# Loads split at the stage seams, experts written out, and attention outputs kept on chip for the projection behind them

## The chip, the core and the metric

One NeuronCore of a Trainium2 chip runs the whole program. The metric is device time in microseconds. The kernel before takes 4740.44 us, the median of three runs (4737.78 to 4746.09). The profile is of one further execution.

## What is computed

Two layers over 4096 tokens of width 256, in float32. The part that matters here:

```python
xn = _layernorm(x)
x = x + _L0_attn_ref(xn, ...) + _L0_ffn_ref(xn, ...)     # linear attention with its feed-forward; eight experts
xn = _layernorm(x)
x = x + _L1_attn_ref(xn, ...) + _L1_ffn_ref(xn, ...)     # causal latent attention; window layers

# _L0_ffn_ref: the two best of 8 experts, each with weight 1
mask = jax.nn.one_hot(top_k_indices, E).sum(axis=-2)
out = jnp.einsum('bse,ehd,bsd->bsh', mask, expert_w, hidden_states) + jnp.einsum('bse,eh->bsh', mask, expert_b)

# _L1_attn_ref, its end: softmax attention of 16 heads of width 16, then
out = out.transpose(0, 2, 1, 3).reshape(b, s, E)
return out @ wo + bo

# _L1_ffn_ref: twice a layer of windowed attention (8 heads of 64, windows of 128) and a gated feed-forward
x = x + o @ wo
h = layernorm(shift_token(x)) * lg + lb
a, g = jnp.split(h @ w1 + b1, 2, axis=-1)
x = x + (a * gelu(g)) @ w2 + b2
```

## The kernel before

Tokens are handled in 32 tiles of 128 rows (`NT`), four to a group (`SUB`), eight groups (`NG`). Each stage is a function with its own `Frame`: it allocates its tiles and semaphores, writes one program for each engine, and closes with a barrier of all engines. Between stages data goes through memory (`xnT_d`, `res_d`, `qk_d`, `o_d`, `sum_d`, `mid_d` and so on). All loads and stores are issued by SyncE (SP), in the order of its program; an SP wait holds back all that stands behind it. Stages run in this order: `setup`, `linear_attention_keys`, `linear_attention_queries`, `experts`, `feed_forward_0`, `latent_projections`, `latent_attention`, `latent_output`, then twice `window_attention` and `feed_forward_1`.

**`experts` (L827).** SP loads `xnT` and `xin` of group 0, the router's weights, all expert weights in one load of 2 MB, and the expert biases `be`. TensorE and VectorE wait for all of these (`weights` at 64). A hardware loop runs over pairs of groups. In each group TensorE computes router logits `rp` (L965), then for each tile four banks `ep` of two experts (L974). Behind tile 0 it turns the mask (`mp`, L981), waits for ScalarE's copy `maskT` (L953), and multiplies it with `be` into `bp` (L985, L988). VectorE ranks the logits (L912 to L930), starts `acc` with `bp + xin` (L938), and adds each expert's product scaled by its mask (L946); every step waits for the one before.

**`latent_attention` (L1815).** For each of 16 heads SP loads stacks `qs`, `ks`, `kd` of 96 rows from six sources of 16 rows each (L1911 to L1913), and values `vs`, `vf`. Head 0 and head 1 are issued at once. TensorE first scans score maxima of head 0, in 60 steps ahead (L2104 to L2138), bound to VectorE's reads (L1997); the maxima come back through `turn` and `load_maxima` (L1923) in two halves of the tiles. Then scores, exponents and products of all heads run, each with the scan of the next head beside it. Outputs gather in `ao`; after the last one, all 4 MB are stored to `o_d` (L1940).

**`latent_output` (L2219).** `o`, `x1`, `wo`, `bo` are loaded; a loop over groups loads the next `o` and `x1`. Per tile TensorE turns `o` (L2303), ScalarE copies `oT` (L2291), TensorE multiplies with `wo` (L2317), GpSimd makes `xb = x1 + bo` (L2272), VectorE adds (L2284), and SP stores the group.

**`window_attention` (L2339).** SP issues rows of tile 0, all of `wqkv` (1.5 MB), `scales`, rows of tiles 1 to 3, `wo`. TensorE and GpSimd wait for all three weights (`weights` at 48), then step through a written-out order of tiles: turn the tile (L2727), project q, k, v (L2733), and so on.

**`feed_forward_1` (L2854).** SP's `load(g)` fetches `h` (the shifted rows), `x` and in the last layer `more`, all on one semaphore; nine loads of weights share another. VectorE's statistics (L3000) wait for the first, and TensorE, ScalarE, VectorE and GpSimd for the second, GpSimd before its first `zg` (L2974). GpSimd runs four `zg`, then four `zb` (L2979), then `xb` (L2984, L2989). TensorE turns `zb` (L3089) and multiplies with `w1` (L3099, L3105, L3113) and `w2` (L3123).

## Time and profile before

| | |
|---|---|
| median of three runs | 4740.44 us |
| the profiled execution | 4734.84 us, its span 4733.1 us |
| TensorE busy | 4223.2 us, 89% |
| ScalarE, GpSimd, VectorE busy | 57%, 51%, 51% |
| mean granted TensorE clock | 0.939 |
| moved by DMA | 237.46 MB, mean 50 GB/s |

| stage | first issue or operation, us |
|---|---|
| `experts` | 326.1 |
| `feed_forward_0` | 645.6 |
| `latent_attention` | 1067.0 |
| `latent_output` | 3093.6 |
| `window_attention`, first | 3163.0 |
| `feed_forward_1`, first | 3664.1 |
| `window_attention`, second | 3948.1 |
| `feed_forward_1`, second | 4447.8 |

Times in rows are microseconds from the start of the span. PE is TensorE, DVE VectorE, ACT ScalarE, POOL GpSimd, SPq the queue of SyncE; L965 is a line of the kernel before. A row of the timeline merges like instructions that follow each other. A float32 matmul appears as two instructions. The granted clock is 1.00 at 2.4 GHz and 0.50 at 1.2 GHz.

### The profile page before, as it was taken

The numbers are of one execution on the slowest core, as the hardware profiler recorded it, in microseconds if no ns is written. First come the engines' busy times: TensorE is split into PE (matmuls) and PEld (weight loads), VectorE is DVE, ScalarE is ACT, GpSimd is POOL, SyncE is SP. The second block draws the span as 40 slices with busy tenths as digits, with TensorE's granted clock in tenths as the row PEclk, the third lists the DMA queues.
The fourth block names the chain that finished last, engine by engine and source line by source line (L and its number), as shares of the span: only waits on it lengthen the run. The fifth ranks groups of instructions, "written<-read, shape, count | busy, mean of one in ns | idle before, by whom it ended". The sixth has DMA issues, their size and how long they took to land. (4 is left out here: it accounts for less than half of the span.)

```text
span 4733.1 us, 94828 instructions
## 1 busy us (share of the span) xinstructions
PE 4223.2 (89%) x35142; PEld 2644.1 (56%) x35142; DVE 2403.0 (51%) x6842; ACT 2687.7 (57%) x4701; POOL 2428.2 (51%) x2035
## 2 busy tenths in 40 slices
PE   7869989785999999999999999859998897999699
PEld 5534446441666666666666666536665454666455
...
DMA packets 293308, 237.46 MB, mean 50 GB/s; under 512 B 105704, under 2 KB 277000, under 8 KB 289544
## 3 DMA queue, kind: packets, MB, share of 16 engines
...
## 5 line engine op out<-in xcount | busy, mean ns | idle before, releaser
L1980 POOL TENSOR_TENSOR mla_low<-mla_prob 128x896 bf16<-128x896 f32 (+2 forms) x1152 | 1700.3, 1506 | 214.3 <-ACT mla_prob L2086 189.9
L2086 ACT ACTIVATE mla_prob<-mla_scores 128x1024 f32<-128x1024 f32 (+2 forms) x1152 | 1095.0, 956 | 274.1 <-PE mla_scores L2157 216.8
L1997 DVE CUSTOM_DVE_ANT_0 mla_larger<-mla_mx,mla_above 128x512 f32<-128x512 f32 (+1 forms) x1152 | 718.2, 632 | 869.9 <-PE mla_mx L2120 787.1
L2179 PE MATMUL mla_op<-mla_vs,mla_prob 128*128 128x49 bf16 x7104 | 660.2, 187 | 47.8 <-DMA mla_kd<-kd_d 24.5
L2076 ACT ACTIVATE mla_above<-mla_md 128x512 f32<-128x512 f32 x1024 | 610.9, 597 | 150.4 <-PE mla_md L2110 61.3
L2157 PE MATMUL mla_scores<-mla_qs,mla_ks 99*128 99x512 bf16 (+3 forms) x2304 | 678.4, 369 | 6.0 <-ACT mla_prob L2086 6.0
L2181 PE MATMUL mla_op<-mla_vs,mla_low 128*128 128x49 bf16 x7104 | 649.6, 185 | 0.0
L2179 PEld LDWEIGHTS mla_op<-mla_vs,mla_prob 128*128 128x128 bf16 x7104 | 541.0, 98 | 159.4 <-POOL mla_low L1980 34.8
L2181 PEld LDWEIGHTS mla_op<-mla_vs,mla_low 128*128 128x128 bf16 x7104 | 472.6, 98 | 198.5 <-issue 5.5
L2508 POOL TENSOR_TENSOR win_rn<-win_ssm,win_half 128x16 f32<-128x16 f32 x64 | 186.4, 2913 | 677.3 <-DVE win_ssm L2534 677.3
L2120 PE MATMUL mla_mx<-mla_ks,mla_qs 96*128 96x512 bf16 (+1 forms) x1152 | 412.0, 377 | 62.4 <-DVE mla_mpart L2006 35.5
L2104 PE MATMUL mla_md<-mla_kd,mla_qs 96*128 96x512 bf16 (+1 forms) x1152 | 418.7, 375 | 37.4 <-DMA mla_kd<-kd_d 36.3
L2176 PE MATMUL mla_op<-mla_vf,mla_prob 128*128 128x17 f32 x2688 | 446.3, 267 | 0.0
L2176 PEld LDWEIGHTS mla_op<-mla_vf,mla_prob 128*128 128x128 f32 x2688 | 378.5, 195 | 0.0
L2733 PE MATMUL win_qkv<-win_wqkv,win_hT 128*128 128x512 f32 x768 | 370.8, 606 | 6.4 <-ACT win_hT L2647 3.6
L2685 ACT ACTIVATE win_prob<-win_sc,win_bias,win_rq 128x256 f32<-128x256 f32 x512 | 281.9, 563 | 32.7 <-DVE win_bias L2598 32.7
L2120 PEld LDWEIGHTS mla_mx<-mla_ks,mla_qs 96*128 96x128 bf16 x1152 | 109.9, 98 | 318.3 <-DVE mla_mpart L1997 152.3
L974 PE MATMUL moe_ep<-moe_we,moe_xnT 128*128 128x512 f32 x512 | 249.4, 644 | 9.8 <-DVE moe_acc L946 9.8
L2157 PEld LDWEIGHTS mla_scores<-mla_qs,mla_ks 99*128 99x128 bf16 x2304 | 232.9, 127 | 30.2 <-ACT mla_prob L2086 9.4
L3023 DVE SCALAR_TENSOR_TENSOR ff_hid<-ff_up,ff_b1c,ff_gate 128x512 f32<-128x512 f32 x96 | 71.9, 749 | 293.2 <-PE ff_up L3105 260.1
L2589 DVE CUSTOM_DVE_ANT_0 win_sc<-win_sc,win_mask 128x256 f32<-128x256 f32 x512 | 201.5, 456 | 34.2 <-PE win_sc L2789 34.2
L2693 ACT ACTIVATE win_probT<-win_sc 128x512 f32<-128x512 f32 x256 | 146.8, 599 | 117.7 <-PE win_sc L2800 117.7
...
## 6 DMA issues: line engine op xcount, KB each, us to landing
...
```

Source lines behind the costliest of these rows:

```text
L1980: nc.gpsimd.tensor_tensor(low[:, n % RING, 0:w], x, high(x), ALU.subtract).then_inc(low_done, 1)
L1997: last = nc.vector.tensor_tensor_reduce(larger[:, at:at + w], mx[:, at:at + w], above[:, k % 2, at:at + w], 1.0, -3e38, ALU.add, ALU.max, ...
L2076: nc.scalar.activation(above[:, k % 2, :], md[:, :], ACT.Relu).then_inc(above_done, 1)
L2086: nc.scalar.activation(prob[:, n % RING, 0:width(n)], score_banks[n % 2][:, 0:width(n)], ACT.Exp, scale=float(HD1) ** -0.5).then_inc(p_don ...
L2104: last = nc.tensor.matmul(md[:, at:at + w], qs[0:DEPTH, h % 2, P * i:P * i + P], kd[0:DEPTH, h % 2, HALF_GROUP * g:HALF_GROUP * g + w], st ...
L2120: last = nc.tensor.matmul(mx[:, at:at + w], qs[0:DEPTH, h % 2, P * i:P * i + P], keys, start=True, stop=True)
L2157: last = nc.tensor.matmul(score_banks[n % 2][:, col:col + w], ks[0:FULL, h % 2, P * k:P * k + P], qs[0:FULL, h % 2, GROUP * c + q0:GROUP * ...
L2176: last = nc.tensor.matmul(o[:, 0:VW], prob[:, n % RING, col + x:col + x + P], vf[:, h % 2, k, :], start=False, stop=False, skip_group_chec ...
L2179: nc.tensor.matmul(o, high(prob[:, n % RING, col + x:col + x + P]), vs[:, h % 2, k, :], start=n == first_of[c] and j == 0 and x == 0, stop ...
L2181: last = nc.tensor.matmul(o, low[:, n % RING, col + x:col + x + P], vs[:, h % 2, k, :], start=False, stop=n == last_of[c] and j == 1, skip ...
L2685: nc.scalar.activation(prob[:, g, k, :], sc[:, 2 * g + e, 2 * P * j:2 * P * j + 2 * P], ACT.Exp, bias=bias[:, g, k:k + 1], scale=rq[:, t % ...
L2733: last = nc.tensor.matmul(qkv[:, b, :], hT[:, c, :], wqkv[:, c, INNER * b:INNER * b + INNER], start=c == 0, stop=c == DC - 1)
```

## The change

- `experts`: the expert weights come in four loads, each issued when the one before has landed. TensorE and VectorE start when the router's tables, `xnT`, `xin` and `be` of the first group are there. The hardware loop is gone: all eight groups are written out. The router of group g+1 runs in tile 1 of group g, its ranking and mask between the sums of tiles 1 to 3, its biases behind tile 3. `bp` and `acc`'s start are handled in halves of two tiles (512 columns). `mask` has two buffers.
- `latent_attention`: head 0's stacks are loaded in two halves of the columns, the first half of all 18 first. Head 1 waits until both are in. Loads of `wo`, `bo` and all 4 MB of `x1` are issued behind the first `load_maxima`. `ao` is a tile of an outer frame, and the store to `o_d` is gone.
- `latent_output`: no loads. Three buffers for `tr`, `yp` and `oT` instead of two, two tiles turned ahead, `bo` added to `x1` in place, all `y` in one tile.
- `window_attention`: `wqkv` in three column blocks, each with its semaphore and with a tile's rows between; GpSimd waits for `scales` only, TensorE for each block and for `wo` where it first uses them.
- `feed_forward_1`: `h` and `x` have semaphores of their own; weights are waited for in three parts (`norms`, `weights`, `late_weights`); `w2`, `b2r` and `x` are issued last. GpSimd alternates `zg` and `zb`.

The core of the diff:

```diff
+            def load(g):
+                if not live(g):
+                    return
+                u = g % 2
+                if g >= 2:
+                    sp.wait_ge(ep_done, BANKS * SUB * (g - 1))
+                sp.dma_start(xnT[:, u, :, :], xnTg[g]).then_inc(turned_in[u], 16)
+                if g >= 2:
+                    sp.wait_ge(start_done, 2 * (g - 2) + 2)
+                sp.dma_start(xin[:, u, :, :], xg[g]).then_inc(loaded[u], 16)
+
+            sp.dma_start(wr[:, :, :], rows(router_wT)).then_inc(router, 16)
+            sp.dma_start(br[:, :], spread(router_b)).then_inc(router, 16)
+            load(0)
+            sp.dma_start(be[:, :], expert_b).then_inc(router, 16)
+            wes = expert_wT.rearrange("(c p) e h -> p c e h", p=P)
+            for b in range(BANKS):
+                sp.dma_start(we[:, :, 2 * b:2 * b + 2, :], wes[:, :, 2 * b:2 * b + 2, :]).then_inc(weights, 16)
+                sp.wait_ge(weights, 16 * b + 16)
+            load(1)
+            for g in range(NG):
+                load(g + 2)
+                sp.wait_ge(acc_done, E0 * SUB * (g + 1))
+                sp.dma_start(rg[g], acc[:, g % 2, :, :]).then_inc(stored[g % 2], 16)
...
+                sp.wait_ge(stored[u], 16 * (NG // 2))
...
+            def begin(g):
+                if not live(g):
+                    return
+                dve.wait_ge(loaded[g % 2], 16 * (g // 2) + 16)
+                if g >= 2:
+                    dve.wait_ge(stored[g % 2], 16 * (g // 2))
+                for h in range(2):
+                    dve.wait_ge(bp_done, 2 * g + h + 1)
+                    nc.vector.tensor_tensor(acc[:, g % 2, 2 * h:2 * h + 2, :], bp[:, h, :].rearrange("p (s d) -> p s d", d=D),
+                                            xin[:, g % 2, 2 * h:2 * h + 2, :], ALU.add).then_inc(start_done, 1)
+
+            def accumulate(g, s):
+                if not live(g):
+                    return
+                t = SUB * g + s
+                dve.wait_ge(start_done, 2 * g + s // 2 + 1)
+                if s == 0:
...
+                for e in range(E0):
+                    if e % 2 == 0:
+                        dve.wait_ge(ep_done, BANKS * t + e // 2 + 1)
+                    else:
+                        dve.wait_ge(acc_done, E0 * t + e)
+                    if e and e % 2 == 0:
+                        dve.wait_ge(acc_done, E0 * t + e)
+                    nc.vector.scalar_tensor_tensor(acc[:, g % 2, s, :], ep[:, e // 2, D * (e % 2):D * (e % 2) + D],
+                                                   mask[:, g % 2, s, e:e + 1], acc[:, g % 2, s, :], ALU.mult, ALU.add).then_inc(acc_done, 1)
+
+            rank(0)
+            choose(0)
+            begin(0)
+            for g in range(NG):
+                accumulate(g, 0)
+                accumulate(g, 1)
+                rank(g + 1)
+                accumulate(g, 2)
+                choose(g + 1)
+                accumulate(g, 3)
+                begin(g + 1)
...
+            def expert_pair(g, s, b):
+                t = SUB * g + s
+                if t == 0:
+                    pe.wait_ge(weights, 16 * b + 16)
+                else:
+                    pe.wait_ge(acc_done, E0 * (t - 1) + 2 * b + 2)
+                for c in range(DC):
+                    last = nc.tensor.matmul(ep[:, b, :], xnT[:, g % 2, c, P * s:P * s + P],
+                                            we[:, c, 2 * b:2 * b + 2, :].rearrange("p e h -> p (e h)"),
+                                            start=c == 0, stop=c == DC - 1)
+                last.then_inc(ep_done, 1)
+
+            route(0)
+            expert_pair(0, 0, 0)
+            expert_pair(0, 0, 1)
+            turn_mask(0)
+            expert_pair(0, 0, 2)
+            add_biases(0)
+            expert_pair(0, 0, 3)
+            for g in range(NG):
+                if g:
+                    for b in range(BANKS):
+                        expert_pair(g, 0, b)
+                for b in range(BANKS):
+                    expert_pair(g, 1, b)
+                    if b == 1:
+                        route(g + 1)
+                for b in range(BANKS):
+                    expert_pair(g, 2, b)
+                expert_pair(g, 3, 0)
+                expert_pair(g, 3, 1)
+                turn_mask(g + 1)
+                expert_pair(g, 3, 2)
+                expert_pair(g, 3, 3)
+                add_biases(g + 1)
...
-            for h in range(2):
-                load_stacks(h)
-                load_values(h)
+            early, rest = slice(0, N // 2), slice(N // 2, N)
+            for columns, landed in ((early, early_stacks), (rest, stacks[0])):
+                spans = slice(columns.start // 2, columns.stop // 2)
+                for r, (a, b) in enumerate(zip(PAIR_Q, PAIR_K)):
+                    rows = slice(HD1 * r, HD1 * r + HD1)
+                    sp.dma_start(qs[rows, 0, columns], qkh[0, 0, a][:, columns]).then_inc(landed, 16)
+                    sp.dma_start(ks[rows, 0, columns], qkh[0, 1, b][:, columns]).then_inc(landed, 16)
+                    sp.dma_start(kd[rows, 0, spans], kdh[0, b][:, spans]).then_inc(landed, 16)
+            load_values(0)
+            sp.wait_ge(stacks[0], LOADS)
+            load_stacks(1)
+            load_values(1)
             load_maxima(0, 0)
+            for target, source, landed in later:
+                sp.dma_start(target, source).then_inc(landed, 16)
...
-            sp.wait_ge(ao_done, NG * H1 + 2)
-            sp.dma_start(o_d.rearrange("(t p) d -> p t d", p=P), ao[:, :, :]).then_inc(stored, 16)
-            sp.wait_ge(stored, 16)
...
-            pe.wait_ge(stacks[0], LOADS)
+            pe.wait_ge(early_stacks, LOADS)
             for t in range(AHEAD):
+                if t == first_half:
+                    pe.wait_ge(stacks[0], LOADS)
...
+            for g in range(NG):
+                sp.wait_ge(y_done, SUB * g + SUB)
+                sp.dma_start(tiles(sum_d)[g], y[:, SUB * g:SUB * g + SUB, :]).then_inc(stored, 16)
+            sp.wait_ge(stored, 16 * NG)
...
+            pool.wait_ge(carried, CARRIED)
+            for t in range(NT):
+                nc.gpsimd.tensor_tensor(x1[:, t, :], x1[:, t, :], bo[:, :], ALU.add).then_inc(xb_done, 1)
...
+            for t in range(NT):
+                dve.wait_ge(xb_done, t + 1)
+                dve.wait_ge(yp_done, t + 1)
+                nc.vector.tensor_tensor(y[:, t, :], yp[:, t % 3, 0:D], x1[:, t, :], ALU.add).then_inc(y_done, 1)
...
+            def turn_tile(t):
+                if t >= 3:
+                    pe.wait_ge(oT_done, t - 2)
                 for c in range(DC):
...
+            turn_tile(0)
+            turn_tile(1)
+            for t in range(NT):
+                if t + 2 < NT:
+                    turn_tile(t + 2)
+                pe.wait_ge(oT_done, t + 1)
+                if t >= 3:
+                    pe.wait_ge(y_done, t - 2)
+                for c in range(DC):
+                    last = nc.tensor.matmul(yp[:, t % 3, 0:D], oT[:, t % 3, c, :], wo[:, c, :], start=c == 0, stop=c == DC - 1)
+                last.then_inc(yp_done, 1)
...
-            sp.dma_start(wqkv[:, :, :], rows(w_qkv)).then_inc(weights, 16)
-            sp.dma_start(scales[:, :], spread(scales_d)).then_inc(weights, 16)
-            load(1)
-            load(2)
-            load(3)
-            sp.dma_start(wo[:, :, :], rows(w_o)).then_inc(weights, 16)
+            sp.dma_start(scales[:, :], spread(scales_d)).then_inc(scales_in, 16)
+            for b in range(3):
+                block_columns = slice(INNER * b, INNER * b + INNER)
+                sp.dma_start(wqkv[:, :, block_columns], rows(w_qkv[:, block_columns])).then_inc(qkv_weights[b], 16)
+                load(b + 1)
+            sp.dma_start(wo[:, :, :], rows(w_o)).then_inc(wo_in, 16)
...
-            pool.wait_ge(weights, 48)
+            pool.wait_ge(scales_in, 16)
...
+                if t == 0:
+                    pe.wait_ge(qkv_weights[b], 16)
...
+            def load_x(g):
+                u = g % RINGX
                 if g >= RINGX:
                     sp.wait_ge(xb_done, SUB * (g - RINGX) + SUB)
-                sp.dma_start(x[:, u, :, :], xg[g]).then_inc(loaded[u], 16)
+                sp.dma_start(x[:, u, :, :], xg[g]).then_inc(x_loaded[u], 16)
                 if extra is not None:
-                    sp.dma_start(more[:, u, :, :], tiles(extra)[g]).then_inc(loaded[u], 16)
+                    sp.dma_start(more[:, u, :, :], tiles(extra)[g]).then_inc(x_loaded[u], 16)
 
             load(0)
-            sp.dma_start(gm[:, :], spread(ln_g)).then_inc(weights, 16)
-            sp.dma_start(bt[:, :], spread(ln_b)).then_inc(weights, 16)
+            sp.dma_start(gm[:, :], spread(ln_g)).then_inc(norms, 16)
+            sp.dma_start(bt[:, :], spread(ln_b)).then_inc(norms, 16)
+            sp.dma_start(b1c[:, :], b1c_d).then_inc(weights, 16)
             sp.dma_start(w1[:, :, :], rows(w_1)).then_inc(weights, 16)
-            sp.dma_start(b1c[:, :], b1c_d).then_inc(weights, 16)
-            sp.dma_start(b2r[:, :], spread(b_2)).then_inc(weights, 16)
             sp.wait_ge(cleared, 1)
             sp.dma_start(w1e[:, :, 0:LAST], rows(w_1[:, ends:HID])).then_inc(weights, 16)
             sp.dma_start(w1e[:, :, SIDE:SIDE + LAST], rows(w_1[:, HID + ends:2 * HID])).then_inc(weights, 16)
-            sp.dma_start(w2[:, 0:FULL1, :], rows(w_2[0:ends, :])).then_inc(weights, 16)
-            sp.dma_start(w2[0:LAST, FULL1, :], w_2[ends:HID, :]).then_inc(weights, 16)
             load(1)
+            sp.dma_start(b2r[:, :], spread(b_2)).then_inc(late_weights, 16)
+            sp.dma_start(w2[:, 0:FULL1, :], rows(w_2[0:ends, :])).then_inc(late_weights, 16)
+            sp.dma_start(w2[0:LAST, FULL1, :], w_2[ends:HID, :]).then_inc(late_weights, 16)
+            load_x(0)
+            load_x(1)
             for g in range(NG):
                 if g + RINGX < NG:
                     load(g + RINGX)
+                    load_x(g + RINGX)
...
-                    pool.wait_ge(weights, WEIGHTS)
+                    pool.wait_ge(norms, NORMS)
                 for s in range(SUB):
                     pool.wait_ge(z_done, SUB * g + s + 1)
                     if g:
                         pool.wait_ge(zb_done, SUB * (g - 1) + s + 1)
                     nc.gpsimd.tensor_tensor(zg[:, s, :], z[:, s, :], gm[:, :], ALU.mult).then_inc(zg_done, 1)
-                for s in range(SUB):
                     pool.wait_ge(zg_done, SUB * g + s + 1)
                     if g:
                         pool.wait_ge(tr_done, SUB * (g - 1) + s + 1)
                     nc.gpsimd.tensor_tensor(zb[:, s, :], zg[:, s, :], bt[:, :], ALU.add).then_inc(zb_done, 1)
-                pool.wait_ge(loaded[u], LOADS * (g // RINGX) + LOADS)
+                if g == 0:
+                    pool.wait_ge(late_weights, LATE)
+                pool.wait_ge(x_loaded[u], X_LOADS * (g // RINGX) + X_LOADS)
...
-        latent_attention(nc, identb, causal_q, causal_k, qk_d, kd_d, v_d, vf_d, o_d)
-        latent_output(nc, a["L1_attn_wo"], a["L1_attn_bo"], ident, o_d, x1_d, sum_d)
+        with Frame(nc, "carry") as f:
+            ao = f.sb("ao", [P, NT, D])
+            x1 = f.sb("x1", [P, NT, D])
+            wo = f.sb("wo", [P, DC, D])
+            bo = f.sb("bo", [P, D])
+            carried = f.sem("carried")
+            later = [(wo[:, :, :], rows(a["L1_attn_wo"]), carried), (bo[:, :], spread(a["L1_attn_bo"]), carried),
+                     (x1[:, :, :], x1_d.rearrange("(t p) d -> p t d", p=P), carried)]
+            latent_attention(nc, identb, causal_q, causal_k, qk_d, kd_d, v_d, vf_d, ao, later)
+            latent_output(nc, ident, ao, x1, wo, bo, carried, 16 * len(later), sum_d)
```

## Rows read from the trace of the kernel before

**Rows 1.** Waits of TensorE: waiter, releaser, us in total, times, longest

```profile
PE ff_tr L3089 <- POOL ff_zb L2979: 49.8, 4, 24.0
...
PE win_tp L2727 <- DMA win_wo<-in_L_ffn_wo: 36.1, 2, 18.4
```

**Rows 2.** Timeline, TensorE, experts: start us, us, what [idle before, releaser]

```profile
340.29 3.58 PE L965 MATMUL moe_rp<-moe_wr,moe_xnT 128*128 128x8 f32 x16 [32.89 <-DMA moe_be<-in_L_ffn_expert_b]
...
356.37 1.12 PE L974 MATMUL moe_ep<-moe_we,moe_xnT 128*128 128x512 f32 x2 [1.24 <-DVE moe_acc L946]
...
639.43 1.02 PE L974 MATMUL moe_ep<-moe_we,moe_xnT 128*128 128x512 f32 x2
```

**Rows 3.** Timeline, TensorE, experts, groups 1 and 7

```profile
378.71 1.85 PE L965 MATMUL moe_rp<-moe_wr,moe_xnT 128*128 128x8 f32 x16
380.42 7.11 PE L974 MATMUL moe_ep<-moe_we,moe_xnT 128*128 128x512 f32 x16
387.37 0.60 PE L981 MATMUL moe_mp<-keep_ident,moe_mask 128*8 128x128 f32 x4
388.64 1.13 PE L985 MATMUL moe_bp<-moe_be,moe_maskT 8*128 8x256 f32 x4 [0.68 <-ACT moe_maskT L953]
390.99 8.83 PE L974 MATMUL moe_ep<-moe_we,moe_xnT 128*128 128x512 f32 x16 [1.22 <-DVE moe_acc L946]
...
602.74 0.51 PE L965 MATMUL moe_rp<-moe_wr,moe_xnT 128*128 128x8 f32 x4
```

**Rows 4.** Windows: busy us (count) of each engine, granted clock, DMA share, GB/s

```profile
356.40:378.70 22.30, 22.30 (x52) 9.61 (x53) 14.49 (x31) 0.00 (x0) 0.00 (x0) 1.00 0.00 1
416.00:453.40 37.40, 35.51 (x93) 16.25 (x93) 18.64 (x54) 0.59 (x1) 0.00 (x0) 0.91 0.13 42
```

**Rows 5.** Tile moe_xin: its loads' time from issue to landing

```profile
DMA to landing us min/median/max: 4.8/5.1/12.6
```

**Rows 6.** Attention's start: DMA of 1067 (first issue) to 1086; timeline

```profile
DMA packets 1267, 2.25 MB, mean 118 GB/s; under 512 B 978, under 2 KB 978, under 8 KB 1074
...
1074.99 0.42 SPq L1913 DMA_DIRECT2D mla_kd<-kd_d  x1
...
1085.98 0.37 PE L2104 MATMUL mla_md<-mla_kd,mla_qs 96*128 96x256 bf16 x1 [36.25 <-DMA mla_kd<-kd_d]
...
1121.93 0.34 PE L2138 MATMUL mla_mx<-keep_identb,mla_mrow 128*96 128x128 bf16 x1 [0.47 <-DVE mla_mpart L1997]
```

**Rows 7.** Output projection: timeline, a DMA issue of the page, a --lines group

```profile
3078.66 0.39 SPq L1940 DMA_DIRECT2D o_d<-mla_ao  x1
...
3102.49 1.11 PE L2303 MATMUL lout_tr<-keep_ident,lout_o 128*128 128x128 f32 x4 [24.64 <-DMA lout_bo<-in_L_attn_bo]
...
o_d<-mla_ao SPq DMA_DIRECT2D x1, 4096.0 KB, 13.5
...
3126.23 1.03 PE L2317 MATMUL lout_yp<-lout_wo,lout_oT 128*128 128x256 f32 x4
...
3127.32 1.03 PE L2317 MATMUL lout_yp<-lout_wo,lout_oT 128*128 128x256 f32 x4
...
L2272 POOL TENSOR_TENSOR lout_xb<-lout_x,lout_bo 128x256 f32<-128x256 f32 x32 | 22.2, 727 | 56.0 <-DMA lout_x<-x_d 31.0 <-DMA lout_bo<-in_L_attn_bo 25.0
...
3158.20 0.42 DVE L2284 TENSOR_TENSOR lout_y<-lout_yp,lout_xb 128x256 f32<-128x256 f32 x1 [0.44 <-PE lout_yp L2317]
```

**Rows 8.** First window stage: DMA from first issue (3163) to 3176.5; timeline

```profile
DMA packets 2817, 3.42 MB, mean 253 GB/s; under 512 B 256, under 2 KB 2560, under 8 KB 2816
...
3177.70 7.00 PE L2733 MATMUL win_qkv<-win_wqkv,win_hT 128*128 128x512 f32 x12 [0.47 <-ACT win_hT L2647]
```

**Rows 9.** First feed-forward of layer 1: timeline from its first issue on

```profile
3670.93 1.41 DVE L3000 BATCH_NORM_STATS2 ff_stats<-ff_h 128x6 f32<-128x256 f32 x4 [6.43 <-DMA ff_x<-mid_d]
...
3682.32 2.77 POOL L2979 TENSOR_TENSOR ff_zb<-ff_zg,ff_bt 128x256 f32<-128x256 f32 x4
...
3686.30 3.56 PE L3099 MATMUL ff_gp<-ff_zT,ff_w 128*128 128x512 f32 x4 [0.47 <-ACT ff_zT L3058]
```

285 lines of the change are left out of this document (111 added, 174 removed).

## The prediction, made before the changed kernel ran

> **What bounds the kernel now.** I read the waits of TensorE first, longest in total at the top [rows 1] (the single ones that are not there stand with their parts below). Most of the large ones are not spread over a loop. They are single stalls of 18 to 36 us (each counted from the engine's last instruction of the stage before), and each lies where one stage hands over to the next: the experts' first matmul behind the load of `be`, the attention's first matmul behind its stacks, the output projection behind `bo`, both window stages behind `wo`, both feed-forwards behind GpSimd's `zb`. One span of 4733.1 us holds them one after the other, since a barrier closes each stage, so what is cut from one seam comes off the end whatever the other seams do. Next I read the experts' group loop in order of time [rows 3] and in windows [rows 4]. There the stall repeats in every group, and the clock of TensorE falls with it. The remaining 1890 us of attention, the long middle, is not touched by the change, and I count nothing there.
>
> **Experts, the loop.** A group of four tiles takes (602.74 - 378.71) / 6 = 37.34 us [rows 3]. Its router matmuls come first, then tile 0, then the mask is turned and TensorE waits: transposes at 387.37, back at expert matmuls at 390.99. In those 3.6 us it does 0.60 + 1.13 us of work, the rest is ScalarE's copy and VectorE freeing a bank. After it the same 16 matmuls take 8.83 us instead of 7.11 [rows 3], and the granted clock of such a group is 0.91, against 1.00 in the stretch from 356.4 to 378.7 that has no such gap [rows 4]: the engine is put back to 1.2 GHz for part of each group. The new order routes group g+1 during tile 1 of g, turns its mask during tile 3, and adds the biases at the end. What is left is work alone: 64 matmuls at 0.43 us = 27.4 (the 16 of tile 0 begin at 380.42 and the transposes after them at 387.37, so 0.43 each and 6.86 per tile), the router's 16 in 1.8, four transposes 0.6, eight bias matmuls about 2.1 (four in 1.13 when just resumed). Sum 31.9 us. VectorE holds: it is busy 18.6 us in such a group [rows 4], and the tightest link is the mask, which needs its last products of tile 2 (1.2 us), then the choice (0.9 us), 2.1 us in all, while TensorE has two pairs of tile 3 in hand, 3.4 us. So 1.3 us of cover; if it were used up, only the overshoot would be paid per group.
> From the first matmul of tile 1 in group 0 to the last matmul the old stage takes 640.45 - 356.37 = 284.1 us [rows 2]. The new one has 31 tiles x 6.86 = 212.7 and seven times 4.5 us for router, mask and biases = 31.3, together 244. Gain 40, between 34 (1 us more per group for changing from one kind of matmul to another) and 42.
>
> **Experts, the start.** Now everything waits for 3.2 MB, until 340.29 [rows 2]. Then `router` needs two small tables, the first `xnT` and `xin`, and `be`. A group load that has the queue nearly to itself lands in 4.8 us [rows 5]; issued about 328.5, it is in at 333.4, so the router starts 7 us sooner. The weights come as four loads, each issued when the one before is in. At 4.3 + 0.4 us each they land about 334, 338, 343 and 348. TensorE is cold (its 16 router matmuls take 3.58 us there and 1.85 in a running group [rows 2, 3]) and uses them at 337, 340, 343, 348, so the last two are just not hidden, and tile 1 starts at 349 to 351 instead of 356.37. Gain 6, between 2 and 8.
> The Trainium skill, page "DMA: Bandwidth & Descriptors", section "Bandwidth", says to batch loads to 1 MiB and more, and its section "Anatomy of one DMA" gives 2.0 us fixed plus bytes over 436 GB/s. That speaks against four dependent quarters of 512 KB: by it they are in 4 x 3.2 = 12.8 us after the first issue where one load needs 6.8, and the stage would still start earlier, as its first quarter is in 3.6 us sooner. The sum uses the row.
>
> **Attention, the start.** 18 loads of head 0 (and its values behind them) go out, the last `kd` at 1074.99, 0.47 us per issue; the first matmul runs at 1085.98 [rows 6]. In those 19 us the queue moves only 118 GB/s, against 253 in a window stage's start [rows 6, 8]: each of these loads goes to 16 partitions. The new code sends the left half of every row first. By issue that is 18 x 0.47 = 8.4 us from 1067; by bytes it is 0.98 MB at 118 GB/s = 8.3 us. With 2 to 3 us to land, the scan starts about 1078. Gain 8; if a half costs as much as a whole, the gain is 0, and the whole stack comes later by up to 8 (36 issues): bounds -2 and +9. The other half is wanted when the scan of the first half is through; its transpose is at 1121.93, 36 us after the start [rows 6], and the half lands about 1087: hidden with over 20 us to spare. Head 1's loads now wait for head 0's. Behind that wait on SP stand head 1's 20 loads and the maxima of head 0, which are ready at 1122 before and 1114 after; the 20 are issued by 1097 to 1110. The 4.4 MB of `x1`, `wo`, `bo` go behind them, and behind those the second maxima, not ready until the scan ends some 60 us later. 4 MB took 13.5 us the other way [rows 7]. Cost nothing; without this cover it would be about 14 us once.
>
> **Attention's end and the output projection.** The last `ao` is written at 3078.63; the store goes out at 3078.66, TensorE starts at 3102.49, the last `y` is at 3158.20 [rows 7]: 80.0 us with its end. The new code keeps `ao`, so after the barrier (some 1.5 us: the store lands in 13.5, at 3092.2, and the stage table has the next issue at 3093.6) matmuls start at once, at 3080.2. Inside a group a tile costs 3127.32 - 3126.23 = 1.09 us, and there TensorE is the pace: 32 tiles = 34.8 us. GpSimd needs 0.73 per tile in all of 22.2 us and VectorE 0.43 [rows 7]; both fit. Add 1.2 for filling and 2 for a cold start (half speed for some 4 us), 0.6 for the last sum: the last `y` ends at 3118.8. Gain 40, between 35 (each tile 1.2 us) and 42. The final store of 512 KB and the barrier stay.
>
> **Window stages (two).** TensorE starts 13.6 us after the first issue, when 3.4 MB are in at 253 GB/s [rows 8]; three projections follow in 7.00 us, done 3184.6. In the new order `wqkv` comes in three blocks of 512 KB with 256 KB of rows between. At the same rate plus 2 us, block 0 is in by about 3169, block 1 by 3172, block 2 by 3175. A cold projection takes 3.4 us, a warm one 1.7, so the third ends at 3177 to 3178.5. Gain 6.5 each, between 3 and 8: 13 for both. What comes next is the same chain of tile 0 as now, only moved.
>
> **Feed-forward stages (two).** Statistics wait for `x` until 3670.93, and in layer 1 for `more` too; then GpSimd waits for all weights, runs four `zg` and four `zb` (the last four from 3682.32, 2.77 us), and the first matmul pair runs at 3686.30 [rows 9]. Now statistics wait for `h` alone (2.5 us sooner; 4 in layer 1), GpSimd for two small rows, and the eight operations of 0.70 us go in pairs, with about 0.05 more each for waiting on their own results. The last `zb` is done at 3678.3 instead of 3685.1. The weights that the matmuls need, 2.2 MB, are in by 3675. Gain 7 in layer 0. Layer 1 gains 8 at first, but loses some when GpSimd adds `x` and `more` (5.5 us), which now are loaded last and hold up group 1's normalization: 7. In layer 0 the pairing frees the 1.5 us that TensorE waits at group 1. Together 15, between 8 and 18.
>
> **Sum.** 40 + 6 + 8 + 40 + 13 + 15 = 122 us off the profiled execution's 4734.84 (span 4733.1 and 1.7 around it) = 4612.8. The median of the runs shown, 4740.44, is 5.6 above that execution, so I forecast 4618.4. With all lower bounds the gain is 34 + 2 - 2 + 35 + 6 + 8 = 83, with all upper ones 42 + 8 + 9 + 42 + 16 + 18 = 135: 4657 and 4605. Not all ends fall on one side.
>
> **Rivals.** (a) The seams give little, as the loads only change places and pieces are slower: attention, windows, feed-forwards and experts' start then give 15 instead of 42, time 4645. For: the loads' engines are 80% busy in those stretches. Against: what is waited for first is a third of the bytes. Chance 0.12. (b) The stall of the experts stays in a new place: the mask's chain takes over 3.4 us, TensorE still pauses, and its clock still falls, so the loop gives about 8 instead of 40: 4650. Against it speak the 1.3 us of cover. Chance 0.06. (c) Slower. The dense experts' stage is not granted the high clock, because pauses at each bank recur. At the lower level 31 tiles x 16 matmuls x 0.43 us more = 213 us, less the 122: +91, time 4831. It decides in our disfavour from 57% of the matmuls at 1.2 GHz. Against: 1.00 is granted from 356.4 to 378.7, where the same matmuls run almost without pause. Chance 0.02. (d) The change does not do what it says, and nothing moves: 4740. The diff shows each part, so 0.01. My forecast with its own variation has 0.79.
>
> **Range and chances.** Forecast's own spread 4603 to 4640; reaching into (a), the range is 4601 to 4645. A measurement of this kernel can tell about 0.2%, 9.5 us, from no change. Faster by more than that: 0.97. Within: 0.01, from (d). Slower: 0.02, which is (c) alone.
>
> **What would show it.** Experts: router of group 1 inside tile 1, no gap before biases, a granted clock near 1.00, 31.9 us per group, the stage some 46 us shorter. Attention's first matmul 11 us after its first issue. No `o_d`; 32 tiles at 1.09 us, no wait for loads. Window: first projection 6 us after the first issue. Feed-forward: first pair 15 us after it, not 22. The forecast is wrong if the experts wait for VectorE or weights, if the early half of the stacks takes as long as all of it, or if the attention's middle changes at all.

## The result, and the profile after

| | before | after |
|---|---|---|
| median of four runs each, same chip | 4739.19 us | 4608.23 us (4605.17 to 4623.46) |
| ratio | | 0.9727, 95% interval [0.9704, 0.9751] |
| the profiled execution, its span | 4734.84, 4733.1 us | 4608.44, 4606.7 us |
| TensorE busy | 4223.2 us, 89% | 4194.7 us, 91% |
| mean granted clock | 0.939 | 0.949 |
| moved by DMA | 237.46 MB | 227.09 MB |

Faster: 126.4 us from span to span, where the forecast had 122; 131.0 us between the medians, 4608.2 us where it had 4618.4.

The waits of TensorE come first again, as in [rows 1]: waiter, releaser, us in total, times, longest.

```profile
PE ff_tr L3167 <- POOL ff_zb L3055: 30.5, 8, 12.9
PE mla_md L2198 <- DMA mla_kd<-kd_d: 27.8, 1, 27.8
...
PE moe_rp L1015 <- DMA moe_be<-in_L_ffn_expert_b: 25.2, 1, 25.2
...
PE ffn_tr L1254 <- DMA ffn_bt<-in_L_attn_beta: 17.7, 1, 17.7
...
PE win_tp L2789 <- DVE win_kT L2580: 8.4, 1, 8.4
PE win_tp L2789 <- DMA win_tab<-in_tables: 8.2, 1, 8.2
...
PE win_qkv L2797 <- DMA win_wqkv<-in_L_ffn_wqkv: 5.9, 2, 3.2
...
PE lout_tr L2367 <- PEq L52: 2.0, 1, 2.0
```

Every stall that the change aimed at is still in the list, and shorter; only the output projection's is gone but for 2.0 us. Each window stage has two now, before its first transposes (8.4 and 8.2 us) and before its first projection (5.9 us in both). The feed-forwards' wait is in eight pieces, two of about 12.8 us and six of 0.8. `ffn_tr`, a seam that the change leaves alone, is as before. Some of each number is the barrier and the tail of the stage ahead, so the gain is read from stage to stage. The length of a stage here is the distance from its first issue to that of the next; the attention's holds the output projection too:

| stage | before | after | gain | forecast |
|---|---|---|---|---|
| up to `experts` | 326.2 | 329.7 | -3.5 | 0 |
| `experts` | 319.4 | 270.0 | 49.4 | 46 |
| `feed_forward_0`, `latent_projections` | 421.4 | 423.7 | -2.3 | 0 |
| attention and output projection | 2095.9 | 2047.1 | 48.9 | 48 |
| windows, both | 1000.9 | 983.3 | 17.6 | 13 |
| `feed_forward_1`, both | 569.3 | 552.9 | 16.3 | 15 |

The two minus signs stand in code that is the same in both kernels. Over the kernels of this study that have this code the start of `experts` lies anywhere from 324.8 to 329.7 us, so 3.5 us is scatter and no cost of the change.

Experts, TensorE in order of time (start us, us, what), against [rows 2, 3]:

```profile
336.22 3.58 PE L1015 MATMUL moe_rp<-moe_wr,moe_xnT 128*128 128x8 f32 x16 [25.19 <-DMA moe_be<-in_L_ffn_expert_b]
339.65 5.78 PE L1048 MATMUL moe_ep<-moe_we,moe_xnT 128*128 128x512 f32 x8
...
349.44 5.46 PE L1048 MATMUL moe_ep<-moe_we,moe_xnT 128*128 128x512 f32 x12
354.75 1.85 PE L1015 MATMUL moe_rp<-moe_wr,moe_xnT 128*128 128x8 f32 x16
356.45 13.98 PE L1048 MATMUL moe_ep<-moe_we,moe_xnT 128*128 128x512 f32 x32
370.27 0.60 PE L1026 MATMUL moe_mp<-keep_ident,moe_mask 128*8 128x128 f32 x4
370.70 3.60 PE L1048 MATMUL moe_ep<-moe_we,moe_xnT 128*128 128x512 f32 x8
374.23 1.99 PE L1037 MATMUL moe_bp<-moe_be,moe_maskT 8*128 8x256 f32 x8
376.15 10.57 PE L1048 MATMUL moe_ep<-moe_we,moe_xnT 128*128 128x512 f32 x24
386.56 1.85 PE L1015 MATMUL moe_rp<-moe_wr,moe_xnT 128*128 128x8 f32 x16
```

Behind the first row none has a bracket, which would show idle time. From router to router a group takes 386.56 - 354.75 = 31.81 us, 37.34 before. The windows, with the same columns as [rows 4], show the clock and VectorE's share:

```profile
354.70:386.50 31.80, 31.80 (x93) 15.54 (x92) 19.09 (x53) 0.59 (x1) 0.00 (x0) 1.00 0.18 50
416.00:453.40 37.40, 37.40 (x118) 19.00 (x117) 20.51 (x56) 0.59 (x1) 0.00 (x0) 1.00 0.14 42
```

Granted clock 1.00 where it was 0.91, and TensorE busy for all 37.40 us and not for 35.51.

Attention's start and end, all engines, against [rows 6, 7]:

```profile
1023.42 0.33 SPq L2017 DMA_DIRECT2D mla_qs<-qk_d  x1
...
1033.97 0.37 PE L2198 MATMUL mla_md<-mla_kd,mla_qs 96*128 96x256 bf16 x1 [27.82 <-DMA mla_kd<-kd_d]
...
3026.45 0.22 DVE L2144 TENSOR_TENSOR carry_ao<-mla_whole,mla_op 128x64 f32<-128x64 f32 x1
3027.87 1.14 PEld L2367 LDWEIGHTS lout_tr<-keep_ident,carry_ao 128*128 128x128 f32 x6 [2.12 <-issue]
3027.88 8.25 POOL L2341 TENSOR_TENSOR carry_x<-carry_x,carry_bo 128x256 f32<-128x256 f32 x12 [2.48 <-POOLq L52]
...
3065.68 0.42 DVE L2348 TENSOR_TENSOR lout_y<-lout_yp,carry_x 128x256 f32<-128x256 f32 x1 [0.44 <-PE lout_yp L2379]
```

The first matmul runs 10.55 us after the first issue, 18.95 before. The last `ao` ends at 3026.67 and the transposes begin 1.2 us later. The last `y` ends at 3066.1: 39.4 us from one to the other, where it was 80.0. Between, from first matmul to last `ao`, lie 1992.7 us, as before (3078.63 - 1085.98 = 1992.65).

First window stage and first feed-forward, TensorE, against [rows 8, 9]; their first issues are at 3070.48 and 3562.50:

```profile
3077.89 7.13 PE L2797 MATMUL win_qkv<-win_wqkv,win_hT 128*128 128x512 f32 x12 [3.22 <-DMA win_wqkv<-in_L_ffn_wqkv]
...
3571.78 0.69 PE L3167 MATMUL ff_tr<-keep_ident,ff_zb 128*128 128x128 f32 x2 [12.73 <-POOL ff_zb L3055]
...
3577.53 3.75 PE L3179 MATMUL ff_gp<-ff_zT,ff_w 128*128 128x512 f32 x4 [0.56 <-ACT ff_zT L3136]
```

Projections start 7.4 us after the first issue (14.7 before), matmul pairs 15.0 us after it (22.2 before). In the second pair of stages it is 7.0 and 15.2, against 14.4 and 23.4.

### The profile page after: what moved, and what is told of

The parts are those of the page before. It is cut to its first block and busy times, and to the rows that moved or that the text cites. A ratio compares the mean times of both kernels' runs of the same rounds, so it can differ in the third digit from the quotient of the medians.

```text
span 4606.7 us, 94128 instructions
## 1 busy us (share of the span) xinstructions
PE 4194.7 (91%) x35142; PEld 2639.3 (57%) x35142; DVE 2403.1 (52%) x6826; ACT 2686.9 (58%) x4701; POOL 2430.3 (53%) x2035
## 2 busy tenths in 40 slices
DMA packets 285493, 227.09 MB, mean 49 GB/s; under 512 B 105784, under 2 KB 267352, under 8 KB 282168
## 3 DMA queue, kind: packets, MB, share of 16 engines
q1 hardware_dynamic: 285048, 221.21, 20.4%
## 5 line engine op out<-in xcount | busy, mean ns | idle before, releaser
L2273 PE MATMUL mla_op<-mla_vs,mla_prob 128*128 128x49 bf16 x7104 | 661.1, 187 | 45.7 <-DMA mla_kd<-kd_d 25.7
L1048 PE MATMUL moe_ep<-moe_we,moe_xnT 128*128 128x512 f32 x512 | 227.3, 600 | 0.0
```

What stands on the lines that cost most here:

```text
L2273: nc.tensor.matmul(o, high(prob[:, n % RING, col + x:col + x + P]), vs[:, h % 2, k, :], start=n == first_of[c] and j == 0 and x == 0, stop ...
```

## Experiments

The theory is that of the forecast: a barrier closes each stage, each seam is worth what its first matmul comes sooner, and the group loop of the experts gets back its idle time and the clock besides. The rivals are named with each run. Short diffs are against the changed kernel unless said otherwise; "behind the first issue" means the time since the stage's first DMA issue. Four kernels ran four times each (`experts_alone`, `paused`, `seams_too`, `held_halves`), the others once.

**Do the parts add up?** The kernel before with only `def experts` replaced by the new one.

> The kernel before with the new experts stage and nothing else. Theory, gains of different stages add up because a barrier closes each stage: the stage shortens by 49 us as in the whole change (270.0 against 319.4 us from its first load to the next stage's), everything else stays, so 4690 us, between 4688 and 4693, and the granted clock of the group loop is 1.00. Rival, part of the gain of 49 us belongs to the other edits (cheaper stages before or after it, or a memory layout that they changed): the stage gives 40 us or less here, 4700 us or more.

Ratio to before 0.9907, interval [0.9871, 0.9944], median 4686.61 against 4732.31 us. The stage is 270.1 us long (270.0 in the changed kernel), its window from 416 to 453.4 has clock 1.00. So the stage's gain is its own and hangs on no other edit. The medians are 45.7 us apart where 49 was expected, and the interval leaves room for 26 to 61 us: they agree with the sum and do not test it closely. The profiled execution had a span of 4698.3; 8.4 us of that come from its attention's middle (first matmul to the end of the last `ao`), which took 2001.1 us and not 1992.7, in code that is the same. That middle scatters from 1985.8 to 2001.1 over all profiles, so single spans say nothing on 10 us, and the small experiments are read at their seam.

**The experts' weights.** Here the forecast of a start was furthest off, 8.7 us gained and not 6.

```diff
-            for b in range(BANKS):
-                sp.dma_start(we[:, :, 2 * b:2 * b + 2, :], wes[:, :, 2 * b:2 * b + 2, :]).then_inc(weights, 16)
-                sp.wait_ge(weights, 16 * b + 16)
+            sp.dma_start(we[:, :, :, :], wes).then_inc(weights, 16)
+            sp.wait_ge(weights, 16)
```

> The changed kernel, the experts' weights as one load of 2 MB behind the router's tables. Theory, bytes set the start: 2 MB at some 250 GB/s plus 2 us are in 10 us after their issue, so the first expert matmuls run about 12.8 us after the stage's first issue and not 9.9, and all that follows is TensorE's own work, so the loop starts 3 us later (2 to 4). Rival, four dependent quarters pay a fixed cost each and one load is the better one: the weights are in before the router's matmuls end, and the loop starts at the same time or up to 1 us sooner.

```diff
-                sp.dma_start(we[:, :, 2 * b:2 * b + 2, :], wes[:, :, 2 * b:2 * b + 2, :]).then_inc(weights, 16)
-                sp.wait_ge(weights, 16 * b + 16)
+                sp.dma_start(we[:, :, 2 * b:2 * b + 2, :], wes[:, :, 2 * b:2 * b + 2, :]).then_inc(quarter[b], 16)
```

> The changed kernel, the four quarter loads of the experts' weights issued at once, each with a semaphore of its own. Theory, transfers in flight share the engines: the first quarter lands late, with the others, and the loop starts 1 to 3 us later than with quarters that wait for each other. Rival, the queue serves them in order: the first quarter lands as now, the last 5 us sooner than now, and since TensorE has work until then in any case, the loop starts at the same time (within 0.5 us).

TensorE with one load (first issue 326.0) and with free quarters (326.6):

```profile
332.50 3.58 PE L1014 MATMUL moe_rp<-moe_wr,moe_xnT 128*128 128x8 f32 x16 [25.23 <-DMA moe_be<-in_L_ffn_expert_b]
338.01 5.36 PE L1047 MATMUL moe_ep<-moe_we,moe_xnT 128*128 128x512 f32 x8 [1.93 <-DMA moe_we<-in_expert_wT]
```

```profile
336.45 6.32 PE L1047 MATMUL moe_ep<-moe_we,moe_xnT 128*128 128x512 f32 x8
...
352.08 1.85 PE L1014 MATMUL moe_rp<-moe_wr,moe_xnT 128*128 128x8 f32 x16
```

With one load the router still starts at 6.5 us, so its part of the gain does not hang on the quarters. The first expert matmuls start at 12.0 us behind the first issue instead of 9.9, TensorE idles 1.93 us, and the stage takes 271.7 us: 1.7 more. The theory holds in kind, at half its size: the load was in 0.8 us sooner than expected, and the eight matmuls behind it, which begin at the lower clock, take 5.36 us where they took 5.78. Free quarters: first expert matmul at 9.8, router of group 1 at 25.5 instead of 25.0; stage 270.4. That is the rival: when TensorE takes the first quarter, at 336.45, 2.4 MB had moved of the 3.1 MB issued up to the last one, so the queue served them about in order, and the waits between them buy nothing that can be seen.

The one load landed 9.7 us after its issue at 328.3. The Trainium skill, page "DMA: Bandwidth & Descriptors", section "Anatomy of one DMA", would give 2.0 + 2.1 MB / 436 GB/s = 6.8 us (an estimate by that page, whose fit is for loads issued by GpSimd; these are issued by SyncE); four dependent quarters took 4.4 us each, where it gives 3.2. These rows are all slower, beside other loads in flight, and the measurement decides. By the page one load would have been in before the router's matmuls ended, and the quarters would have been of no use.

**What does a pause cost the group loop?**

```diff
                 expert_pair(g, 3, 1)
-                turn_mask(g + 1)
                 expert_pair(g, 3, 2)
                 expert_pair(g, 3, 3)
+                turn_mask(g + 1)
                 add_biases(g + 1)
```

> The changed kernel with the mask's transposes moved from the middle of tile 3 to its end, straight ahead of the bias matmuls, so that TensorE waits for ScalarE's copy once per group, some 1.1 us, 7 times. Theory, a pause costs its own length and the clock besides: the matmuls behind it run slower by the 1.7 us that the kernel before lost per group, the granted clock of a group falls to 0.91 to 0.96, and the loop is longer by 7 x 2.8 = 20 us. Rival, only the idle time counts at a pause this short: 8 us, and a granted clock of 1.00.

Ratio to before 0.9782, interval [0.9745, 0.9819]. The stage takes 287.4 us, 17.4 more, and the granted clock of a group (403.08 to 437.28) is 0.95. TensorE around the second pause, and then the windows behind it (columns as above):

```profile
401.81 0.60 PE L1026 MATMUL moe_mp<-keep_ident,moe_mask 128*8 128x128 f32 x4
403.08 2.21 PE L1037 MATMUL moe_bp<-moe_be,moe_maskT 8*128 8x256 f32 x8 [0.68 <-ACT moe_maskT L1000]
405.22 12.00 PE L1048 MATMUL moe_ep<-moe_we,moe_xnT 128*128 128x512 f32 x24
```

```profile
403.08:405.00 1.92, 1.92 (x8) 1.40 (x8) 0.66 (x1) 0.00 (x0) 0.00 (x0) 0.93 0.93 265
405.00:408.20 3.20, 3.20 (x5) 1.43 (x5) 0.73 (x2) 0.00 (x0) 0.00 (x0) 0.51 0.94 293
408.20:410.00 1.80, 1.80 (x5) 0.79 (x5) 0.97 (x2) 0.00 (x0) 0.00 (x0) 1.00 0.18 64
```

The pause is 0.68 us, shorter than the 1.1 expected. Nearly two microseconds after it (about three behind each of the last three pauses) the granted clock is at 0.5 for some three microseconds, though TensorE is busy all through: the 24 matmuls take 12.00 instead of 10.57 us, the biases 2.21 instead of 1.99. Six of the seven pauses are followed by such a stretch, the first one is not; the one behind the fourth pause is about twice as long (0.51 from 473.1 to 479.9). Seven pauses are 4.7 us. The slow stretches cost 11.5 us: 1.65, 1.64, 3.34, 1.69, 1.69 and 1.5 in order. The transposes, which now run to their end ahead of the wait (0.60 us and not the 0.43 after which the next matmul follows), are 1.2. Sum 17.4. So the clock is the larger part of the price, as the theory has it, and the order of the new loop is worth more than the time in which TensorE stood still. What makes the clock fall is less sure. The edit does two things: it puts a pause in, and it brings the four transposes (8 columns of weights) and the eight bias matmuls (8 rows) next to each other, where full matmuls stood between them. The changed kernel has the same small matmuls apart and keeps 1.00; no run has them together without a pause, or a pause between full matmuls.

**The attention's start.** First, head 0's stacks whole:

```diff
-            early, rest = slice(0, N // 2), slice(N // 2, N)
-            for columns, landed in ((early, early_stacks), (rest, stacks[0])):
...
+            load_stacks(0)
```

> The changed kernel with the stacks of head 0 loaded in one piece each (18 loads, not 36), all else as changed. Theory of the forecast: the first matmul comes when the last of the loads that it waits for is in, which is 8 us later than with halves: 18.9 us after the stage's first issue instead of 10.55, and the kernel is 8.4 us longer. Rival, part of the gain at this start came from head 1's loads no longer being in flight beside head 0's: then the start is at 13 to 17 us and the loss is 3 to 6 us.

The first matmul runs 19.0 us behind the first issue: 8.4 us later, all of it from the halves and none from head 1's loads. Which sets the start, the issues or the bytes? In the forecast both came to the same time.

```diff
+            for r, b in enumerate(PAIR_K):
+                rows = slice(HD1 * r, HD1 * r + HD1)
+                act.dma_start(kd[rows, 0, 0:N // 4], kdh[0, b][:, 0:N // 4]).then_inc(early_stacks, 16)
+                if r % 2 == 0:
+                    act.dma_start(ks[rows, 0, 0:N // 2], qkh[0, 1, b][:, 0:N // 2]).then_inc(early_stacks, 16)
...
-            nc.gpsimd.memset(ks[DEPTH:P, :, :], 1.0)
+            nc.gpsimd.memset(ks[DEPTH:P, 0, :], 1.0)
+            nc.vector.memset(ks[DEPTH:P, 1, :], 1.0)
```

> The changed kernel with the first halves of head 0's stacks issued by two engines, nine by SyncE and nine by ScalarE, and GpSimd's clearing of ks shared with VectorE, so that it is no floor (it ends 7.5 us after the stage's start now). Both bounds of the forecast gave the same gain for halves, 8.4 us by issues and 8.3 by bytes; this run tells them apart. Theory, issues set the start: the last of nine goes out at 4.2 us and lands at 6.7, the first matmul runs at 7.0 us and not 10.55, gain 3.6 us. Rival, bytes do (118 GB/s into 16 partitions a load): 0.98 MB take as long as now, and the gain is under 1 us.

All engines of that run, first issue 1020.12:

```profile
1023.73 0.42 SPq L2020 DMA_DIRECT2D mla_ks<-qk_d  x1
1023.82 0.44 ACTq L2167 DMA_DIRECT2D mla_kd<-kd_d  x1
...
1024.06 0.13 POOL L2048 MEMSET mla_zeros<- 128x16 f32 x1
1024.21 0.41 SPq L2018 DMA_DIRECT2D mla_qs<-qk_d  x1
...
1031.25 0.37 PE L2208 MATMUL mla_md<-mla_kd,mla_qs 96*128 96x256 bf16 x1 [28.41 <-DMA mla_kd<-kd_d]
```

Clearing ends at 4.1 us (VectorE's share at 4.4), the last two of the eighteen first halves go out at 3.6 and 3.7 us (the issue at 1024.21 is already one of the second halves), and still the first matmul comes at 11.1 us. So issues do not set the start of this version. Were the first halves slowed by the second ones? That was tried in the version with more seams split (below):

```diff
+                if columns is early:
+                    sp.wait_ge(early_stacks, LOADS)
```

> The version with more seams split (seams_too), with one edit: in the attention's start the second halves of head 0's stacks are issued only when all first halves are in. With two queues all first halves were issued by 5 us, yet the first matmul came 11.1 us after the first issue; two readings are left. Theory, the first halves were slowed by the second ones, whose issues SyncE began at 5 us: held back, the first halves land at 7 us, the first matmul runs at 7.5 us, and the kernel is 3 us shorter. Rival, the 0.98 MB of first halves alone take this long at the 117 to 138 GB/s that these loads into 16 partitions are given: the first matmul stays at 9.5 to 11 us, and nothing or 1 us is gained.

First matmul at 8.9 us, between the two. What its DMA moved from the first issue to 8.8 us, in forty slices, and in sum:

```profile
GB/s 0 0 0 0 168 205 196 177 280 205 261 168 149 75 205 131 186 112 168 84 205 140 158 149 140 112 224 75 186 75 158 37 47 0 0 0 0 0 0 0
DMA packets 576, 0.98 MB, mean 112 GB/s; under 512 B 288, under 2 KB 288, under 8 KB 576
```

And the sum of the run with two queues, from its first issue to 11.1 us:

```profile
DMA packets 857, 1.51 MB, mean 136 GB/s; under 512 B 421, under 2 KB 421, under 8 KB 856
```

A slice is 0.22 us, so the 0.98 MB moved between 0.9 and 7.3 us, at 153 GB/s. With the second halves let go, 1.51 MB had moved from 0.8 us on, at 147 GB/s. It is one rate, and both readings have a part: about 2 us of the 11.1 were the second halves sharing it, the rest is the transfer of what is needed.

Both of these runs issue the first halves from two engines. How full the DMA engines are tells them from the kernels with one; the last two figures of a row are their busy share (about 1 is full) and GB/s. In order: the changed kernel, whole stacks, two queues (its later part), held halves.

```profile
1023.40:1034.00 10.60, 0.03 (x1) 0.06 (x2) 0.00 (x0) 0.00 (x0) 7.44 (x5) 0.50 0.45 108
```

```profile
1018.00:1037.00 19.00, 0.00 (x0) 0.00 (x0) 0.00 (x0) 0.00 (x0) 7.43 (x5) 0.50 0.99 117
```

```profile
1025.10:1031.20 6.10, 0.00 (x0) 0.00 (x0) 0.00 (x0) 0.00 (x0) 0.00 (x0) 0.50 1.08 135
```

```profile
1002.60:1011.40 8.80, 0.00 (x0) 0.00 (x0) 3.47 (x1) 0.00 (x0) 4.02 (x5) 0.50 0.69 112
```

With whole stacks the engines are full, and bytes set the start. With halves from one queue they are busy for less than half the time: the last first half goes out only at 1031.37, 8.0 us behind the first issue, and the first matmul runs 2.6 us later. So in the changed kernel it is the issues that set the start. With two queues the engines are full again (held halves: 0.69 of 8.8 us is 6.1 us, nearly all of the 6.4 in which bytes moved), and bytes set it. That is why neither edit pays much by itself: two queues without the hold start no sooner than one (11.1 and, in the version below, 10.6 us, against 10.55), and with the hold they win 1.6 us. Held halves from one queue were not run. The Trainium skill, page "DMA: Bandwidth & Descriptors", section "Issuing engines are not separate DMA queues", says that issuing from several engines saves only sequencer time, as all loads run on the same 16 DMA engines. These runs agree: once the engines are full, the second issuer brings nothing more, and the sequencer time is what it saved, 1.6 us with the second halves held. The kernel as a whole gained nothing measurable from the held halves: 4588.28 us, 0.9692 [0.9666, 0.9717], against 4589.87, 0.9708 [0.9681, 0.9734].

**The rows of the output projection.**

```diff
             load_maxima(0, 0)
-            for target, source, landed in later:
-                sp.dma_start(target, source).then_inc(landed, 16)
...
                     load_values(h + 2)
+            sp.wait_ge(ao_done, NG * H1 + 2)
+            for target, source, landed in later:
+                sp.dma_start(target, source).then_inc(landed, 16)
```

> The changed kernel with the 4.4 MB that the output projection needs (x1, wo, bo) loaded only once the last ao is written, as where the store of the kernel before stood. Theory: the forecast named 14 us as the price without the cover of the attention; the output projection's first transposes come 13 to 16 us later than now, and the attention itself, from its first matmul to its last ao, stays at 1992.7 us (within 0.5), since the loads cost it nothing now. Rival, the loads in the attention cost something there: the attention gets shorter by a microsecond or more. Rival on size: at the rate of 4 MB in 13.5 us less what the barrier hides, under 11 us.

```profile
3015.01 0.43 SPq L2036 DMA_DIRECT2D carry_x<-x_d  x1
3032.32 1.54 PE L2368 MATMUL lout_tr<-keep_ident,carry_ao 128*128 128x128 f32 x6 [19.06 <-DMA carry_x<-x_d]
```

From last `ao` to the first transposes it is 18.3 us instead of 1.2: the cover is worth 17 us, above the 14 of the forecast and the 16 expected here. The load of 4 MB took 17.3 us from its issue behind `wo` and `bo`, where the store of as much took 13.5 [rows 7]. The middle of the attention took 1985.8 us, the shortest of all, 7 us below the changed kernel. That is what the rival says, but the middle scatters from 1986.9 to 2000.9 in kernels that do load the rows in it, so one profile doesn't settle it; whether the 4.4 MB cost the attention some microseconds stays open.

```diff
-        tr = f.psum("tr", [P, 3, 512])
-        yp = f.psum("yp", [P, 3, 512])
+        tr = f.psum("tr", [P, 2, 512])
+        yp = f.psum("yp", [P, 2, 512])
-                if t + 2 < NT:
-                    turn_tile(t + 2)
+                if t + 1 < NT:
+                    turn_tile(t + 1)
```

> The changed kernel, the output projection with two banks each for transposes and products and one tile turned ahead, as before, and not three banks and two tiles. Theory: what the stage gained came from the rows being there (no round trip, no loads between groups), and its pace of 1.09 us per tile is TensorE's own at either depth, as inside a group of the kernel before: last ao to last y 39.4 us, up to 1 us more. Rival, the third bank carries the pace: 0.2 us or more per tile, 6 us in all.

Last `ao` to last `y`: 0.2 us longer. The third bank and the second tile ahead are worth nothing that can be seen; what is left for the 40.6 us is that `ao` and the rows are on chip. The adding of `bo` in place and the single tile for `y` were not tried apart.

**Windows and feed-forwards.**

```diff
+            sp.dma_start(wqkv[:, :, :], rows(w_qkv)).then_inc(qkv_weights, 16)
             for b in range(3):
-                sp.dma_start(wqkv[:, :, block_columns], rows(w_qkv[:, block_columns])).then_inc(qkv_weights[b], 16)
                 load(b + 1)
```

> The changed kernel with wqkv of both window stages as one load of 1.5 MB, ahead of the rows of tiles 1 to 3; the waits for scales and wo stay apart from it. Theory, blocks matter by bytes: 2 MB must be in for the first projection, which runs 10 us after the stage's first issue and not 7.4, and each window stage is 2.5 us longer, 5 us in both. Rival, the gain is all from no longer waiting for wo, scales and the rows of tiles 1 to 3: the first projection is later, but the second and third follow warm and at once, and the stages stay within 0.5 us of the changed kernel's.

```profile
3078.45 8.38 PE L2796 MATMUL win_qkv<-win_wqkv,win_hT 128*128 128x512 f32 x12 [6.29 <-DMA win_wqkv<-in_L_ffn_wqkv]
```

First projections at 10.5 and 10.9 us behind the first issue, not 7.4 and 7.0. The first projection of the next tile is at 20.4 and 19.2 instead of 16.1 and 15.7: 4.3 and 3.5 us lost. The stages are 497.6 and 496.5 us long, above all others with blocks (491.9 to 495.4, 491.3 to 495.4). So of the 7.2 us at this seam the blocks carry about four, and by subtraction the waits that were split off about three; the theory stands, at more than its size.

```diff
                     nc.gpsimd.tensor_tensor(zg[:, s, :], z[:, s, :], gm[:, :], ALU.mult).then_inc(zg_done, 1)
+                for s in range(SUB):
                     pool.wait_ge(zg_done, SUB * g + s + 1)
```

> The changed kernel with GpSimd's eight operations of a group in the old order, four zg and then four zb, in both feed-forward stages. Theory: their sum is the same and the last zb ends at the same time, so the first matmul pair stays 15.0 us after the first issue (within 0.5 us), and the pairing is worth at most 1.5 us per stage, in group 1; the 7 us gained at the start came from waiting for two small rows and not for all weights. Rival, the pairing is what brought it: the first pair comes 3 us later or more in each stage.

First pairs at 14.7 and 14.8 us, 0.4 sooner than with alternation. The stages are 277.4 and 277.9 us long, the others with alternation 275.5 to 276.6 and 275.6 to 277.1: the alternation is worth about 1 us per stage, later on, and nothing at the start.

**A version with more seams split.** Two seams that the change leaves alone:

```diff
             sp.dma_start(y[:, 0, :, :], yg[0]).then_inc(y_loaded[0], 16)
+            sp.dma_start(b1c[:, :], b1).then_inc(weights, 16)
             sp.dma_start(w1[:, :, :], rows(w1T)).then_inc(weights, 16)
+            sp.dma_start(w2[:, :, :], rows(w2T)).then_inc(late_weights, 16)
...
-            pe.wait_ge(weights, 96)
+                    pe.wait_ge(weights, 32)
                     pe.wait_ge(yT_done, 4 * g + 4)
...
-            setup(nc, a["L0_attn_proj"], projbd)
-            linear_attention_keys(nc, x,
+            linear_attention_keys(nc, a["L0_attn_proj"], x,
```

In `feed_forward_0` the transposes wait for `y` alone, the first matmuls for `b1c` and `w1`, GpSimd and the second matmuls for the rest. The 16 loads of the projection table go out in the keys' stage, behind its first three loads.

> A version meant to beat both: the changed kernel with the two-queue start of the attention, the first feed-forward stage's wait for all weights split up (transposes need y alone, the first matmuls w1 and its bias, GpSimd the rest), and the 16 small loads of the projection table moved from a stage of their own into the keys' stage, behind its first rows. Theory, every seam counts once and in full: 3.5 us for the attention's start, 7 us for the feed-forward (its first transposes come at 5 us and not 12.7), and 10 us for the table (its stage takes from 7.3 to 17.5 us now and its first use is at 38.3): 20 us, 4588 us. Rival, the next load is late in each place (w1 in the feed-forward, rows 0 in the keys' stage) and half of it is given back: 4598 us.

Median 4589.87 us, ratio 0.9708 [0.9681, 0.9734]. Its waits of TensorE:

```profile
PE ffn_tr L1266 <- DMA ffn_y<-y_d: 8.8, 1, 8.8
...
PE keys_kv L345 <- POOL keys_ones L198: 7.8, 1, 7.8
```

The keys' stage starts at 7.1 us, not 17.5; `feed_forward_0` takes 270.1 us instead of 279.4, since its first matmuls run at 7.3 us behind the first issue and not 16.0. These two are 19.7 us. The third edit, the two queues at the attention, gave none of its 3.5. So the theory is right in two places of three. The median is 18 us below the changed kernel's, but the kernel before was 7 us faster beside it (4731.90 against 4739.19), and the intervals of the two ratios overlap ([0.9681, 0.9734] and [0.9704, 0.9751]). By the times alone this version beats the kernel before, and is not told apart from the changed kernel, with the held halves or without; that it is faster rests on the two stages, whose gain is well above their scatter.

## Why the prediction was right, and where it was not

- **Frame.** One stall after the other, closed by barriers, each worth its own size: shown by the stages' lengths and by the experts alone, 270.1 us in the one kernel and 270.0 in the other.
- **Experts, the loop.** 31.9 us per group forecast, 31.81 measured. Router inside tile 1, no gap, clock 1.00, as listed. The forecast put the slower 16 matmuls down to the clock; with a pause of 0.68 us put back in, beside small matmuls, the clock falls again. Was it the hardware loop that went, and not the order? The rows of before leave no room for that. From 386.5 to 602.7 TensorE was busy for 204.83 of 216.20 us at clock 0.91, which by an estimate is 2.0 us per group of standing still and 3.4 of slower work, 5.3 of the 5.5 us that a group became shorter:

```profile
386.50:602.70 216.20, 204.83 (x523) 93.35 (x522) 109.83 (x299) 3.52 (x6) 0.00 (x0) 0.91 0.11 36
```

- **Experts, the start.** The term that was mis-sized: 6 us forecast, 8.7 measured, just outside its bounds of 2 to 8. Tile 1 starts at 349.44 + 4 x 0.43 = 351.2, which is 21.5 us behind the first issue, 30.2 before (356.37 [rows 2] less 326.21). The step that failed is "4.3 + 0.4 us each they land about 334, 338, 343 and 348": the quarters took 4.4 us each, and counted from the first issue the last was in at 19.2 us, not at 21.8. "So the last two are just not hidden" failed with it: TensorE asks for the last quarter 19.7 us behind the first issue and has no idle time before it. With the router started 0.7 us sooner than forecast, TensorE's own work alone set the start of tile 1. The loop part gave the other 0.7 or so that the stage has above 46.
- **Attention, the start.** 8 us forecast, 8.4 measured, and whole stacks give all of it back. The two bounds, by issue and by bytes, agreed by chance. In the changed kernel the first holds: its DMA engines were busy for 0.45 of that time. The forecast did not say that bytes bound the whole stacks and issues the halves. "The scan starts about 1078" was 11 us behind the first issue, and it was 10.55.
- **Output projection.** 40 us forecast, 40.6 measured; 1.09 us per tile (transposes at 3041.99, 3043.08, 3044.16). "4 MB took 13.5 us the other way" was too small a price for the cover: a load of that size took 17.3 us. The cover held, so at the seam it cost nothing; whether the loads cost the attention something stays open.
- **Windows.** 13 us forecast, 17.6 by the two stage lengths. At the seam it is 7.2 us (23.3 to 16.1, first projection of the next tile) and 7.4, so 14.6; the rest can lie in the scatter of these stages, 491.3 to 495.4 us with the same blocks. "First projection 6 us after the first issue" was 7.4 and 7.0: block 0 was later than bytes at 253 GB/s plus 2 us.
- **Feed-forwards.** 15 us forecast, 16.3 measured, first pairs at 15.0 and 15.2 where 15 was said. The forecast gave the pairing 1.5 us in layer 0 only; it is about 1 in each.
- **Rivals.** That the seams give 15 us in all and not 42 fell: they gave 8.7 + 8.4 + 17.6 + 16.3 = 51. That the experts' stall stays fell, but its mechanism is real: 17.4 us of the loop's gain went as soon as the mask's copy was waited for. The dense loop was granted the full clock, so the slower case fell too.
- **Luck.** The attention's middle took 1992.7 us in both profiles, while the same code gives 1985.8 to 2001.1. They could have fallen up to 15 us apart, and the spans with them. The closeness of 126 to 122 also hides a start of the experts 2.7 us and windows 4.6 us above the forecast, and 5.8 us of scatter the other way in stages that did not change.
